# Two graph layers on eight cores: inputs stored so that each load reads one contiguous block

## The chip, the cores and the metric

The kernel runs on all eight NeuronCores of one Trainium2 chip. The rows of the batch are shared out, two to a core, and no core talks to another. The metric is the device time of the slowest core, in microseconds (us). Arranging the inputs in the host's memory before the launch is not part of it.

## What is computed

`x` is 16 x 512 x 256 (batch, nodes, features) and `adj` 512 x 512, all in float32. A graph layer and a gated graph layer follow one another, each behind a layer norm and with a residual:

```python
h = jnp.maximum(_layernorm(x), 0.0)
x = x + (einsum('nm,bmd->bnd', adj, h) @ l0_weight + l0_bias)
h = h0 = jnp.maximum(_layernorm(x), 0.0)
for _ in range(3):
    a = einsum('nm,bmd->bnd', adj, h)
    av = concatenate([a, a], axis=-1)         # both adjacencies are adj
    z = sigmoid(lin(av, w3) + lin(h, u3))
    r = sigmoid(lin(av, w4) + lin(h, u3))
    hv = tanh(lin(av, w5) + lin(r * h, u5))
    h = (1.0 - z) * h + z * hv
x = x + h
```

## The kernel before

A core holds two rows of the batch, 0 and 1. A row is 512 nodes x 256 features, kept as 128 partitions x 4 node tiles x 256 (`xs`). The adjacency lies transposed as 128 partitions x 4 tiles x 512 (`adj_raw`, which shares the buffer `staging`). Every product is made in three passes of float32r pieces: each operand is split into a high part (a copy by ScalarE) and a low part (a subtraction by VectorE or GpSimd, called POOL here), and TensorE adds high-high, low-high and high-low in PSUM.

All loads are issued by SyncE (SP) on one queue, in an order written out by hand. Each has a semaphore of its own:

```python
load_x(0, 0)      # row 0, node tiles 0 and 1
load_adj(0); load_adj(1)
load_x(0, 1)
load_adj(2); load_adj(3)
load_x(1, 0)
# then the layer-0 weight, load_x(1, 1), the bias row,
# U3, the gate weights W4, W3, W5, then U5 and the gate biases
```

The loads of x and adjacency are 256 KB, 2 KB for each of the 128 partitions. The gate weights (`gate_raw`, 512 KB each, 4 KB a partition) hold two halves which POOL adds (`gate_sum`, L326), as both adjacencies are one. `l0_weight` is stored as `[128, 2, 256]` and loaded whole, so that its DRAM side is one contiguous block already in the kernel before.

The engines follow lists written out by hand. VectorE takes the norm statistics of row 0's first half (`norm_stats`, L725) as soon as it lands, centres it (L742), then waits for the second half, then for row 1. In between lie the low parts of the adjacency (L716) and of the normed rows (L749). ScalarE makes the high parts: `split_adj` (L580) waits for each adjacency tile in turn, with `norm_first` (L594) in between. POOL has the powers for the inverse deviations (L315), low parts (L320, L223), the addition of the bias row to x (`add_bias`, L333) and the gate sums. TensorE runs 20 transposes ahead of the data, then the adjacency products of row 0, of row 1, the projections with `l0_weight` (L422), and then six slots: three steps of the gated layer for each row, in turn. Between slots, the state goes back to node order by small copies within SBUF.

Of the kernel before, what the change touches and what calls it, by code (L numbers as in the profile page):

```python
# [1 line left out]

# [6 lines left out]
CORES = 8  # L27
P = 128
# [3 lines left out]
ACT = mybir.ActivationFunctionType  # L32
EPS = 1e-5


U3, W4, W3, W5, U5, W0 = range(6)

BIAS_Z, BIAS_R, BIAS_V = range(3)


def adjacency_blocks_kernel(nc, x, adj_t, l0_weight, l0_bias, gate_weights, u_weights, gate_biases, out):
    ROWS, _, T, D = x.shape
    N = T * P
    J = D // P
    HALF = T // J
    STEPS = 3
    SLOTS = ROWS * STEPS
    END = SLOTS - 1
    SQUARE = 32
    G = P // SQUARE  # L50
    assert ROWS == 2 and T == 4 and J == 2

    NORMS = 4
    BACKS = SLOTS - 2
# [2 lines left out]
    with ctx:  # L62
# [6 lines left out]
        def banks(name):  # L69
            return [ctx.enter_context(nc.psum_tensor(f"{name}{j}", [P, N], F32)) for j in range(J)]  # L70


        ps_a, ps_z, ps_r, ps_v = banks("ps_a"), banks("ps_z"), banks("ps_r"), banks("ps_v")

        mix_bank = [ps_a, ps_r] + [ps_a] * SLOTS
# [1 line left out]

        ident = sb("ident", [P, P])
        minus_half = sb("minus_half", [P, HALF])


        staging = sb("staging", [P, T, N])
        adj_raw = staging
# [4 lines left out]
        gate_raw = sb("gate_raw", [P, 3, 2, J, D])  # L88
        w_sum = sb("w_sum", [P, 6, J, D])
# [2 lines left out]
        bias_row = sb("bias_row", [P, D])  # L92
        bias_raw = sb("bias_raw", [P, 2, 3, J])
        gate_bias = sb("gate_bias", [P, 3, J])


        def per_row(name, shape, dt=F32):
            return [sb(f"{name}{s}", shape, dt) for s in range(ROWS)]
# [1 line left out]
        xs = per_row("xs", [P, T, D])  # L100
# [24 lines left out]
        rstd = sb("rstd", [P, NORMS, T])  # L125
        shift = sb("shift", [P, ROWS, T])
        table_probe = sb("table_probe", [P, 1])


        x_loaded = [[sem(f"x_loaded{s}_{b}") for b in range(J)] for s in range(ROWS)]  # L130
        adj_loaded = [sem(f"adj_loaded{k}") for k in range(T)]
# [33 lines left out]
        def half(b):  # L165
            return slice(b * HALF, (b + 1) * HALF)

# [10 lines left out]

        def mixed_parts(q, part, j):


            to = part[q % 2][:, j, :]
            to = to.rearrange("p (t g q) -> p g t q", g=G, t=T) if q < ROWS else by_quadrant(to)
            return to, by_quadrant(mix_bank[q][j][:])
# [17 lines left out]
        def landed_square(e, g):  # L202
            return landed[quadrant(g), e * N // G * J:(e + 1) * N // G * J]

        first_squares = squares.rearrange("p (e j n) -> p e j n", e=G, j=J)
        first_landed = landed.rearrange("p (j n) -> p j n", j=J)

# [13 lines left out]
            engine.tensor_tensor(w_lo[:, w], w_sum[:, w], w_hi[:, w].bitcast(F32),  # L223
                                 ALU.subtract).then_inc(w_lo_ready[w], 1)

        PIECES = 2
        last_bank = [ps_v, ps_z]

# [5 lines left out]
        @block.sync  # L236
        def _(sp):
            def load_x(s, b):
                sp.dma_start(xs[s][:, half(b), :], x[s, :, half(b), :]).then_inc(x_loaded[s][b], 16)

            def load_adj(k):
                sp.dma_start(adj_raw[:, k, :], adj_t[:, k, :]).then_inc(adj_loaded[k], 16)  # L242

            load_x(0, 0)
            load_adj(0)
            load_adj(1)
            load_x(0, 1)
            load_adj(2)
            load_adj(3)
            load_x(1, 0)  # L250
            sp.dma_start(w_sum[:, W0], l0_weight).then_inc(w_loaded[W0], 16)
            load_x(1, 1)
            sp.dma_start(bias_row[:], l0_bias.partition_broadcast(P)).then_inc(bias_row_loaded, 16)
            for w, g in ((W4, 1), (W3, 0), (W5, 2)):
                if w == W4:
                    sp.dma_start(w_sum[:, U3], u_weights[:, 0]).then_inc(w_loaded[U3], 16)
                sp.dma_start(gate_raw[:, g], gate_weights[:, g]).then_inc(w_loaded[w], 16)
            sp.dma_start(w_sum[:, U5], u_weights[:, 1]).then_inc(w_loaded[U5], 16)
            sp.dma_start(bias_raw[:], gate_biases).then_inc(gate_bias_loaded, 16)

            def move_state(c):
                sp.wait_ge(state_squared, c + 1)
                if c == 0:

                    sp.wait_ge(h_init, ROWS * J)
                else:

                    sp.wait_ge(nat_lo_ready, T * (4 + c))
                for e in range(G):
                    for g in (e, (e + 1) % G, (e - 1) % G):  # L270
                        sp.dma_start(landed_square(e, g), state_square(e, g)).then_inc(near_moved[c], 16)

            def move_x2(s, quadrants):

                by_place = x2_squares[s].rearrange("p (e j n) -> p e j n", e=G, j=J)
                sp.wait_ge(x2_squared, s + 1)
                for g in quadrants:
                    for e in range(G):
                        sp.dma_start(outs[s][quadrant(e), :, tile(g)],
                                     by_place[quadrant(g), e, :, :]).then_inc(x2_moved[s], 16)  # L280


            sp.wait_ge(first_squared, 1)
            for g in range(G):
                for e in (g, (g + 1) % G, (g - 1) % G):
                    sp.dma_start(first_landed[quadrant(e), :, tile(g)],
                                 first_squares[quadrant(g), e, :, :]).then_inc(first_near_moved, 16)


            for c in range(BACKS):  # L290
                move_state(c)
                move_x2(c // 2, range(c % 2 * G // 2, (c % 2 + 1) * G // 2))


            for j in range(J):
                sp.wait_ge(out_ready, j + 1)
                sp.dma_start(out[0, j], outs[0][:, j, :]).then_inc(out_stored, 16)
            for i in range(PIECES):
                for j in range(J):
                    sp.wait_ge(out_ready, J + i * J + j + 1)  # L300
                    sp.dma_start(out[1, j, :, piece(i)], outs[1][:, j, piece(i)]).then_inc(out_stored, 16)
            sp.wait_ge(out_stored, 16 * (J + PIECES * J))

        @block.gpsimd
        def _(pool):
# [53 lines left out]
            pool.wait_ge(gate_bias_loaded, 16)  # L359
            pool.tensor_tensor(gate_bias[:], bias_raw[:, 0], bias_raw[:, 1], ALU.add).then_inc(gate_bias_ready, 1)  # L360


            pool.wait_ge(first_squared, 1)
            for g in range(G):
                e = (g + 2) % G
# [16 lines left out]
        def _(pe):  # L382
# [32 lines left out]
                pe.wait_ge(w_lo_ready[w], 1)  # L415

            def project(s, t, k, i):


                to = proj_bank[s][t // HALF][:, (t % HALF) * D:(t % HALF + 1) * D]  # L420
                rows, columns = ((a_hi, w_hi), (a_lo, w_hi), (a_hi, w_lo))[i]
                return pe.matmul(to, rows[s][:, k, tile(t)], columns[:, W0, k, :],  # L422
                                 start=(k == 0 and i == HIHI and t % HALF == 0),
                                 stop=(k == J - 1 and i == LOHI and t % HALF == HALF - 1), skip_group_check=True)
# [95 lines left out]
                        for j in range(J):  # L520
                            weighted(last_bank[i][j], U5, j, rh_hi, rh_lo, False, True, piece(i)).then_inc(v_done, 1)


            WARM_TURNS = 20
            pe.wait_ge(ident_ready, 1)
            for _ in range(WARM_TURNS):
                pe.transpose(ps_v[0][:, 0:P], ident[:], ident[:])


            for b in range(J):  # L530
                nodes = range(b * HALF, (b + 1) * HALF)
# [4 lines left out]
                for j in range(J):  # L536
                    for k in nodes:
                        mm = mix(0, 0, j, k, HILO, start=False, stop=(k == T - 1))
                    if b == J - 1:
                        mm.then_inc(adj_done, 1)  # L540


            def mix_half(b):
                for j in range(J):
# [32 lines left out]
        def _(act):  # L577
# [52 lines left out]
            def slot(c):  # L630
# [52 lines left out]
                if c < SLOTS - 2:  # L683
                    for j in range(J):
                        act.wait_ge(h_new, J * c + j + 1)
                        act.activation(h_hi[s][:, j, :], h[s][:, j, :], ACT.Copy).then_inc(h_hi_ready, 1)


            act.wait_ge(ident_ready, 1)
            act.activation(table_probe[:], ident[:, 0:1], ACT.Sigmoid)  # L690
# [22 lines left out]
        def _(dve):  # L713
# [108 lines left out]
            def slot(c):  # L822
                s = c % 2
# [43 lines left out]
                if c < END:  # L867
                    for j in range(J):
                        dve.wait_ge(v_ready, J * c + j + 1)
                        dve.tensor_tensor(v[:, j, :], v[:, j, :], z[:, j, :], ALU.mult).then_inc(zv_ready, 1)  # L870
                    for j in range(J):
                        dve.wait_ge(zv_ready, J * c + j + 1)
                        dve.wait_ge(keep_ready, J * c + j + 1)
                        dve.tensor_tensor(h[s][:, j, :], v[:, j, :], keep[:, j, :], ALU.subtract).then_inc(h_new, 1)
                    if c == 0:
                        split_state(1, 1)
                    if c < BACKS:
                        squares_of_state(c)
                        split_state(c + 2, s)
                else:  # L880

                    for j in range(J):
                        dve.wait_ge(x2_moved[1], 16 * G * G)
                        dve.wait_ge(keep_ready, J * c + j + 1)
                        dve.tensor_tensor(rest[:, j, :], outs[1][:, j, :], keep[:, j, :],
                                          ALU.subtract).then_inc(rest_ready, 1)

                    def last_product(i, j):
                        dve.wait_ge(v_ready, J * c + i * J + j + 1)
                        dve.tensor_tensor(v[:, j, piece(i)], v[:, j, piece(i)], z[:, j, piece(i)],  # L890
                                          ALU.mult).then_inc(zv_ready, 1)

                    def last_sum(i, j):
                        dve.wait_ge(zv_ready, J * c + i * J + j + 1)
                        dve.wait_ge(rest_ready, j + 1)
                        dve.tensor_tensor(outs[1][:, j, piece(i)], v[:, j, piece(i)], rest[:, j, piece(i)],
                                          ALU.add).then_inc(out_ready, 1)


                    last_product(0, 0)  # L900
                    last_product(0, 1)
                    last_sum(0, 0)
                    last_product(1, 0)
                    last_sum(0, 1)
                    last_product(1, 1)
                    last_sum(1, 0)
                    last_sum(1, 1)


            norm_stats(0, 0)  # L910
            norm_var(0, 0)
# [57 lines left out]
            for c in range(SLOTS):  # L969
                slot(c)  # L970


def build_program(in_shapes, out_shape):
    nc = bass.Bass("TRN2", target_bir_lowering=False)
    args = [nc.dram_tensor(name, shape, F32, kind="ExternalInput").ap() for name, shape in in_shapes.items()]
    result = nc.dram_tensor("out", out_shape, F32, kind="ExternalOutput").ap()
    adjacency_blocks_kernel(nc, *args, result)
    return nc


# [32 lines left out]
```

## Time and profile before

| | |
|---|---|
| Median of 3 runs | 162.26 us (162.22 to 162.39) |
| Span of the profiled execution, slowest core (7) | 160.2 us |
| Between that span and the median of the runs | 2.1 us |
| Spans of the eight cores | 157.4 (core 6) to 160.2 us; core 0 159.7 us |
| TensorE busy on core 7 | 146.9 us, 92% of the span |
| VectorE, ScalarE, POOL busy | 114.7, 76.6, 34.9 us |
| HBM read, written by a core | 4.59 MB, 1.05 MB |

The times in the rows below are microseconds from the first instruction of the core's span. Instructions are named by the line of the kernel and by the tiles that they write and read. A DMA is listed under SPq at its issue; its landing is the time at which the last of its parts has reported.

### The profile page before, as it was taken

How to read it: one execution, taken by the hardware profiler on the slowest of the kernel's cores; microseconds unless marked ns; L12 is line 12 of the kernel's file. 1: busy time of each engine (PE TensorE's matmuls, PEld its weight loads, DVE VectorE, ACT ScalarE, POOL GpSimd, SP SyncE). 2: the span in 40 equal slices, each digit the busy share in tenths (PEclk: the TensorE clock that was granted, in tenths of full speed). 3: DMA queues.
4: the chain of work that ended last, by engine and by line, in shares of the span. 5: the costliest groups of instructions: out<-in, count | busy, mean ns of one | idle time of the engine just before them, and what ended most of it. 6: DMA issues, size and time to landing. Idle time of an engine off the chain costs nothing.

```text
span 160.2 us, 2547 instructions; the slowest of 8 cores (157.4 to 160.2 us)
## 1 busy us (share of the span) xinstructions
PE 146.9 (92%) x652; PEld 119.3 (74%) x652; DVE 114.7 (72%) x228; ACT 76.6 (48%) x138; POOL 34.9 (22%) x53
## 2 busy tenths in 40 slices
PE   5559999767999999999999999999999999999990
PEld 5437797636788888788888788888878888887890
DVE  0368989999478969678585886729676396544884
ACT  3156522651159566366434764248642395133831
POOL 1138691891725000400040000400004000000000
PEclk9965999995699999999999999999999999999998
DMA  4899800000002200312012110221102211012003
GB/s 116 178 223 323 297 16 0 0 2 0 2 0 58 62 17 0 82 50 56 13 33 73 43 51 4 49 61 53 35 0 59 56 45 41 0 53 80 4 0 131
DMA packets 9646, 9.48 MB, mean 59 GB/s; under 512 B 2272, under 2 KB 7264, under 8 KB 9632
## 3 DMA queue, kind: packets, MB, share of 16 engines
q1 hardware_dynamic: 8992, 8.66, 19.2%
q0 software_dynamic: 640, 0.66, 1.7%
q8 instruction: 6, 0.10, 0.2%
q14 instruction: 8, 0.07, 0.1%
HBM read 4.59 MB, written 1.05 MB: 35 GB/s over the span
## 4 chain that ended last, share of the span: by engine, by line
PE 74%; DVE 7%; issue 7%; DMA 6%; SPq 2%; ACT 1%; DVEq 1%; POOL 0%; ACTq 0%; POOLq 0%
PE ps_a L398 22%; PE ps_z L408 7%; PE ps_z L407 7%; PE ps_z L409 7%; PE ps_v L408 6%; PE ps_v L407 6%; PE ps_v L409 6%; DMA xs<-x 6%; PE ps_r L408 4%; PE ps_r L407 3%; PE ps_r L409 3%; DVE stats L725 2%; DVE xn L762 1%; SPq L242 1%; DVE nat_lo L771 1%
## 5 line engine op out<-in xcount | busy, mean ns | idle before, releaser
L378 POOL DMA_DIRECT2D staging<-staging x16 | 7.9, 499 | 64.1 <-DVE staging L818 64.1
L398 PE MATMUL ps_a<-adj_hi,nat_hi 128*128 128x512 f32 x56 | 17.6, 437 | 3.8 <-ACT nat_hi L594 3.8
L398 PE MATMUL ps_a<-adj_hi,nat_lo 128*128 128x512 f32 x56 | 18.1, 441 | 2.4 <-DVE nat_lo L771 2.4
L608 ACT ACTIVATE a_hi<-ps_a 128x512 fp32r<-128x512 f32 x14 | 8.3, 598 | 24.4 <-PE ps_a L398 24.4
L779 DVE TENSOR_TENSOR a_lo<-ps_a,a_hi 128x512 fp32r<-128x512 f32 x14 | 9.5, 685 | 12.6 <-ACT a_hi L608 12.6
L398 PE MATMUL ps_a<-adj_lo,nat_hi 128*128 128x512 f32 x56 | 17.2, 434 | 0.0
L398 PEld LDWEIGHTS ps_a<-adj_hi,nat_hi 128*128 128x128 f32 x56 | 11.7, 213 | 6.7 <-issue 4.0
L398 PEld LDWEIGHTS ps_a<-adj_hi,nat_lo 128*128 128x128 f32 x56 | 11.6, 210 | 6.6 <-issue 4.0
L846 DVE TENSOR_TENSOR r<-ps_r,hu 128x512 f32<-128x512 f32 x12 | 8.3, 692 | 9.1 <-PE ps_r L409 9.1
L398 PEld LDWEIGHTS ps_a<-adj_lo,nat_hi 128*128 128x128 f32 x56 | 12.0, 214 | 3.1
L647 ACT ACTIVATE r<-r,gate_bias 128x512 f32<-128x512 f32 x12 | 8.5, 724 | 11.5 <-DVE r L846 11.5
L870 DVE TENSOR_TENSOR v<-v,z 128x512 f32<-128x512 f32 x10 | 6.9, 693 | 9.4 <-ACT v L673 9.4
L673 ACT ACTIVATE v<-ps_v,gate_bias 128x512 f32<-128x512 f32 x10 | 6.9, 690 | 11.8 <-PE ps_v L409 11.8
L408 PE MATMUL ps_z<-a_lo,w_hi 128*128 128x512 f32 (+1 forms) x28 | 10.6, 380 | 0.0
L407 PE MATMUL ps_z<-a_hi,w_hi 128*128 128x512 f32 (+1 forms) x28 | 10.6, 378 | 0.0
L409 PE MATMUL ps_z<-a_hi,w_lo 128*128 128x512 f32 (+1 forms) x28 | 10.6, 378 | 0.0
L407 PE MATMUL ps_z<-h_hi,w_hi 128*128 128x512 f32 x24 | 9.5, 397 | 0.0
L408 PE MATMUL ps_r<-a_lo,w_hi 128*128 128x512 f32 x24 | 9.5, 397 | 0.0
L408 PE MATMUL ps_z<-h_lo,w_hi 128*128 128x512 f32 x24 | 9.5, 396 | 0.0
L409 PE MATMUL ps_z<-h_hi,w_lo 128*128 128x512 f32 x24 | 9.5, 395 | 0.0
L407 PE MATMUL ps_r<-a_hi,w_hi 128*128 128x512 f32 x24 | 9.5, 394 | 0.0
L409 PE MATMUL ps_r<-a_hi,w_lo 128*128 128x512 f32 x24 | 9.4, 394 | 0.0
(107 smaller groups left out, 352.6 us busy)
## 6 DMA issues: line engine op xcount, KB each, us to landing
staging<-staging SPq DMA_DIRECT2D x60, 32.0 KB, 1.9
gate_raw<-gate_weights SPq DMA_DIRECT2D x3, 512.0 KB, 9.7
xs<-x SPq DMA_DIRECT2D x4, 256.0 KB, 7.9
staging<-adj_t SPq DMA_DIRECT2D x4, 256.0 KB, 6.7
outs<-xs SPq DMA_DIRECT2D x32, 32.0 KB, 1.9
staging<-staging POOLq DMA_DIRECT2D x20, 32.0 KB, 1.8
w_sum<-u_weights SPq DMA_DIRECT2D x2, 256.0 KB, 10.0
out<-outs SPq DMA_DIRECT2D x2, 256.0 KB, 2.0
```

Of the source, the lines that this page charges most:

```text
L378: pool.dma_start(landed_square(e, (e + 2) % G), state_square(e, (e + 2) % G)).then_inc(opposite_moved[c], 16)
L398: return pe.matmul(mix_bank[q][j][:], rows[s][:, k, tile(j)], columns[:, k, :], start=start, stop=stop, skip_group_check=True)
L407: pe.matmul(to, whi, hi[:, k, nodes], start=(start and k == 0), stop=False, skip_group_check=True)
L408: pe.matmul(to, whi, lo[:, k, nodes], start=False, stop=False, skip_group_check=True)
L409: mm = pe.matmul(to, wlo, hi[:, k, nodes], start=False, stop=(stop and k == J - 1), skip_group_check=True)
L608: act.activation(to, sums, ACT.Copy).then_inc(a_hi_ready, 1)
L647: act.activation(r[:, j, :], r[:, j, :], ACT.Sigmoid, bias=gate_bias[:, BIAS_R, j:j + 1]).then_inc(r_ready, 1)
L673: act.activation(v[:, j, :], ps_v[j][:], ACT.Tanh, bias=gate_bias[:, BIAS_V, j:j + 1]).then_inc(v_ready, 1)
L725: ins = dve.bn_stats(stats[:, k, t, :], (xs, x2)[k // 2][k % 2][:, t, :])
L779: dve.tensor_tensor(to, sums, high.bitcast(F32), ALU.subtract).then_inc(a_lo_ready, 1)
L846: dve.tensor_tensor(r[:, j, :], ps_r[j][:], hu[:, j, :], ALU.add).then_inc(r_sum_ready, 1)
L870: dve.tensor_tensor(v[:, j, :], v[:, j, :], z[:, j, :], ALU.mult).then_inc(zv_ready, 1)
```

## The change

The inputs that are loaded in pieces get the piece as their first dimension. `x` becomes `[row, half, partition, tile, feature]` instead of `[row, partition, tile, feature]`; a half was read as 2 KB runs 4 KB apart. `adj_t` becomes `[tile, partition, node]`, where 2 KB runs were 8 KB apart. `gate_weights` becomes `[gate, partition, ...]`, where 4 KB runs were 12 KB apart, and `u_weights` `[which, partition, ...]`, where 2 KB runs were 4 KB apart. The loads keep their sizes, order, targets and semaphores. `l0_weight`, `l0_bias`, `gate_biases` and the output are as before, and so is every instruction of the other engines. Blank lines go, so line numbers shift.

```diff
-    ROWS, _, T, D = x.shape
+    ROWS, J, _, HALF, D = x.shape
+    T = J * HALF
     N = T * P
-    J = D // P
-    HALF = T // J
...
             def load_x(s, b):
-                sp.dma_start(xs[s][:, half(b), :], x[s, :, half(b), :]).then_inc(x_loaded[s][b], 16)
+                sp.dma_start(xs[s][:, half(b), :], x[s, b]).then_inc(x_loaded[s][b], 16)
             def load_adj(k):
-                sp.dma_start(adj_raw[:, k, :], adj_t[:, k, :]).then_inc(adj_loaded[k], 16)
+                sp.dma_start(adj_raw[:, k, :], adj_t[k]).then_inc(adj_loaded[k], 16)
...
                 if w == W4:
-                    sp.dma_start(w_sum[:, U3], u_weights[:, 0]).then_inc(w_loaded[U3], 16)
-                sp.dma_start(gate_raw[:, g], gate_weights[:, g]).then_inc(w_loaded[w], 16)
-            sp.dma_start(w_sum[:, U5], u_weights[:, 1]).then_inc(w_loaded[U5], 16)
+                    sp.dma_start(w_sum[:, U3], u_weights[0]).then_inc(w_loaded[U3], 16)
+                sp.dma_start(gate_raw[:, g], gate_weights[g]).then_inc(w_loaded[w], 16)
+            sp.dma_start(w_sum[:, U5], u_weights[1]).then_inc(w_loaded[U5], 16)
...
-        "adj_t": np.asarray(adj).reshape(4, P // 4, T, P, T).transpose(3, 4, 0, 2, 1).reshape(P, T, N),
+        "adj_t": np.asarray(adj).reshape(4, P // 4, T, P, T).transpose(4, 3, 0, 2, 1).reshape(T, P, N),
-        "gate_weights": np.stack(gates, axis=1),
-        "u_weights": np.stack([tiled(L1_gnn_u3_w), tiled(L1_gnn_u5_w)], axis=1),
+        "gate_weights": np.stack(gates),
+        "u_weights": np.stack([tiled(L1_gnn_u3_w), tiled(L1_gnn_u5_w)]),
...
-    in_maps = [{"x": np.ascontiguousarray(x[c * rows:(c + 1) * rows].reshape(rows, P, T, D)), **shared}
-               for c in range(CORES)]
+    halves = x.reshape(B, P, J, T // J, D).transpose(0, 2, 1, 3, 4)
+    in_maps = [{"x": np.ascontiguousarray(halves[c * rows:(c + 1) * rows]), **shared} for c in range(CORES)]
```

## Rows read from the trace of the kernel before

**Rows 1.** the page, rate of the DMA in 40 slices of 4 us

```profile
GB/s 116 178 223 323 297 16 0 0 2 0 2 0 58 62 17 0 82 50 56 13 33 73 43 51 4 49 61 53 35 0 59 56 45 41 0 53 80 4 0 131
```

**Rows 2.** stretch, busy us of engines (instructions), clock, DMA share, GB/s; core 7

```profile
44.00:160.20 116.20, 112.23 (x504) 91.21 (x502) 81.70 (x149) 59.59 (x107) 11.31 (x22) 1.00 0.15 42
```

**Rows 3.** the chain in order of time, its first load (start, us)

```profile
3.86 9.03 DMA xs<-x
```

**Rows 4.** VectorE in order of time, two waits for x (brackets: idle before)

```profile
9.24 0.75 DVE L725 BATCH_NORM_STATS2 stats<-xs 128x6 f32<-128x256 f32 x2 [3.45 <-DMA xs<-x]
...
12.98 0.75 DVE L725 BATCH_NORM_STATS2 stats<-xs 128x6 f32<-128x256 f32 x2 [0.30 <-DMA xs<-x]
```

**Rows 5.** SP's issues in order of time, core 7 (start, us)

```profile
1.06 0.39 SPq L239 DMA_DIRECT2D xs<-x  x1
1.52 0.89 SPq L242 DMA_DIRECT2D staging<-adj_t  x2
2.44 0.43 SPq L239 DMA_DIRECT2D xs<-x  x1
2.92 0.90 SPq L242 DMA_DIRECT2D staging<-adj_t  x2
3.86 0.80 SPq L239 DMA_DIRECT2D xs<-x  x1
4.70 0.76 SPq L251 DMA_DIRECT2D w_sum<-l_weight  x1
```

**Rows 6.** DMA issues one by one, core 7, same order (last: us to landing)

```profile
xs<-x SPq DMA_DIRECT2D x1, 256.0 KB, 2.7
...
staging<-adj_t SPq DMA_DIRECT2D x1, 256.0 KB, 5.0
...
staging<-adj_t SPq DMA_DIRECT2D x1, 256.0 KB, 6.5
...
xs<-x SPq DMA_DIRECT2D x1, 256.0 KB, 6.7
...
staging<-adj_t SPq DMA_DIRECT2D x1, 256.0 KB, 6.9
...
staging<-adj_t SPq DMA_DIRECT2D x1, 256.0 KB, 8.5
...
xs<-x SPq DMA_DIRECT2D x1, 256.0 KB, 9.0
...
w_sum<-l_weight SPq DMA_DIRECT2D x1, 256.0 KB, 9.6
```

**Rows 7.** SP's issues in order of time, core 0

```profile
2.91 0.91 SPq L242 DMA_DIRECT2D staging<-adj_t  x2
...
3.86 1.90 SPq L239 DMA_DIRECT2D xs<-x  x1
...
5.80 0.66 SPq L251 DMA_DIRECT2D w_sum<-l_weight  x1
```

**Rows 8.** DMA issues one by one, core 0, same order

```profile
staging<-adj_t SPq DMA_DIRECT2D x1, 256.0 KB, 7.8
...
xs<-x SPq DMA_DIRECT2D x1, 256.0 KB, 8.2
...
w_sum<-l_weight SPq DMA_DIRECT2D x1, 256.0 KB, 6.9
```

**Rows 9.** the page, packets of all DMA by size

```profile
DMA packets 9646, 9.48 MB, mean 59 GB/s; under 512 B 2272, under 2 KB 7264, under 8 KB 9632
```

**Rows 10.** busy time by stretch, core 7, 4 to 6 us

```profile
4.00:6.00 2.00, 2.00 (x12) 1.83 (x10) 1.58 (x7) 0.00 (x0) 0.61 (x1) 1.00 0.61 101
```

**Rows 11.** POOL in order of time, the first sum of a gate

```profile
22.31 1.47 POOL L326 TENSOR_TENSOR w_sum<-gate_raw 128x512 f32<-128x512 f32 x1
```

**Rows 12.** busy time from 36 to 44 us, core 7 and then core 6

```profile
36.00:44.00 8.00, 7.06 (x19) 5.56 (x19) 5.76 (x16) 1.12 (x2) 3.44 (x5) 0.57 0.00 1
...
36.00:44.00 8.00, 7.86 (x34) 6.39 (x35) 7.78 (x18) 3.07 (x6) 3.72 (x4) 1.00 0.00 1
```

## The prediction

> **What bounds the kernel now.** I read the head of the page first, then the stretches, then the chain, then the queue of loads one by one. The stretch from 44 us to the end holds 112.23 us of matmuls in 116.20 us [rows 2]: that part is at the tensor engine's pace, it reads nothing that the change touches, and I cost it at nothing. All loads of inputs lie in the first five slices of the page (each 4 us), and there the rate is only 116, 178 and 223 GB/s before it reaches 323 [rows 1]. So the change can act only on the first 22 us, and it reaches the end only through what waits for a load there.
>
> The chain of waits says what that is: after six issues by SP it runs for 9.03 us through the load of the first half of row 1, and then through VectorE [rows 3]. VectorE's own list gives the price: it stands idle 3.45 us for the second half of row 0 and 0.30 us for the first half of row 1, 3.75 us together; the first wait began when its work had run out, at 9.24 - 3.45 = 5.8 us [rows 4]. Behind these waits VectorE has work nearly all the time until the long products start near 37 us, so an earlier landing moves what follows by about as much, up to those 3.75 us. A gain beyond that needs work to be removed, and the change removes none.
>
> Now the loads themselves. A landing is the issue time plus the time to landing. On core 7, the slowest [rows 5, 6]: first half of row 0 at 1.06 + 2.7 = 3.8 us; adjacency 0 at 1.52 + 5.0 = 6.5; adjacency 1, issued 0.45 later, at 1.97 + 6.5 = 8.5; second half of row 0 at 2.44 + 6.7 = 9.1; adjacency 2 at 2.92 + 6.9 = 9.8; adjacency 3 at 3.39 + 8.5 = 11.9; first half of row 1 at 3.86 + 9.0 = 12.9; the layer-0 weight at 4.70 + 9.6 = 14.3. The steps between landings are 2.7, 2.0, 0.6, 0.7, 2.1, 1.0 and 1.4 us, all for 256 KB. On core 0 adjacency 2 lands at 2.91 + 7.8 = 10.7 and the first half of row 1 at 3.86 + 8.2 = 12.1: two loads in 1.4 us, 0.7 each. The layer-0 weight then comes at 5.80 + 6.9 = 12.7, a step of 0.6 [rows 7, 8].
>
> **The change, part by part.** *Descriptors.* Every load before reads runs of 2 KB per partition (4 KB for the gates). If the block is contiguous, the runs could in principle become larger. The kernel has a control: the layer-0 weight is one contiguous block already. The page counts 9632 - 7264 = 2368 packets of 2 to 8 KB [rows 9]. Eleven input loads of 256 KB at 128 runs are 1408, three gates at 128 are 384, two whole stores 256, and the 20 copies that POOL issues leave 320, 16 each: the sum is 2368 only if the contiguous weight too is cut into 128 runs. So I cost the descriptors at nothing: same number, same sizes, before and after.
>
> *Issue.* SP's issue of the contiguous weight takes 0.76 us beside 0.80 us for the strided load ahead of it [rows 5]. The bounds are -0.04 and +0.04 us an issue. Only the six issues up to row 1 can matter, and the loads land five to nine us after issue, so they queue behind each other and not behind SP. I take nothing. The order of the queue is unchanged, nothing is moved past another queue, and no wait is added.
>
> *Where the bytes lie.* This is what is left: 2 KB runs spaced 4 KB (x, two weights), 8 KB (adjacency) or 4 KB runs spaced 12 KB (gates) become adjacent. Is spacing what makes the loads slow? For it: the three largest steps on core 7, 2.7, 2.0 and 2.1, are all adjacency, the one with the widest 2 KB spacing. Against it: adjacency 2 on the same core took 0.7, and on core 0 adjacency 3 and the half of row 1 took 0.7 each, the same as the contiguous weight's 0.6 there [rows 7, 8]. 256 KB in 0.7 us is some 370 GB/s, whereas core 7 at 4 to 6 us moved 101 GB/s with its DMA engines busy 61% [rows 10]. And contiguity gave no protection: the contiguous weight took 1.4 us on core 7, twice the full-rate step. The slow stretches come and go with time and core. I therefore take zero as the likeliest value, with these ends. The best: every load at 0.7. Then the second half of row 0 lands at 3.8 + 3 x 0.7 = 5.9 us, 0.1 us behind VectorE's last work, row 1 at 8.0 is fully covered by the 3.4 us of work between the waits, and 3.75 - 0.1 = 3.6 us are gained. The worst is the rate of the contiguous weight on core 7, 1.4, for all six loads up to row 1: 8.4 us instead of 9.1, which would still be a gain; against the x halves beside it (0.6 and 1.0, mean 0.8) it is 0.6 worse a load. On core 0 it is not worse at all [rows 7, 8].
>
> The Trainium skill, "DMA: Bandwidth & Descriptors", section "Latency and other measured facts", has a rule for this change rather than against it: row pitches of large powers of two slow a load, and the remedy named is a contiguous tile. Its measured cases begin at a pitch of 512 KiB, and ours are 4 to 12 KB; the trace agrees only half, since the 8 KB pitch is once slow (2.7) and once at full rate (0.7). By that rule the sum would be that of the second rival below; by the rows it is zero.
>
> *Weights and gates.* All of them have landed when the rate falls to 16 GB/s in the slice that begins at 20 us [rows 1], and POOL first adds a gate at 22.31 us [rows 11], behind its additions of the bias row, which wait for VectorE. These two us cover the weights. If they slipped by more, POOL's sum, and behind it the split of that weight, would be late. Costed at nothing either way.
>
> **The sum.** Span 160.2 us and 2.1 us around it make 162.3, and the median of the runs is 162.26. Sum of the edits: 0 + 0 + 0. Forecast 162.2 us.
>
> **The rivals.**
>
> *First, the forecast: spacing does not matter.* 162.0 to 162.5 us. It fails if the adjacency steps shrink together on all cores. Chance 0.45. A sentence beside it: the Trainium skill's "HBM Reference", section "Specifications (TRN2)", says that two cores share a memory domain; stalls made by a neighbour would remain, and no row here separates the neighbours.
>
> *Second, spacing is what stalls the adjacency.* Over the full-rate 0.7 the adjacency loads 0 and 1 cost 2.0 + 1.3 = 3.3 us on core 7, ahead of the 3.45 us wait. If all of it goes, the time is 159.0; the outer end, with everything at 0.7, is 162.3 - 3.6 = 158.7. As half of the strided steps are at full rate already, I price it at half, 1.7 us: 160.6 us. Chance 0.28.
>
> *Third, slower: adjacent runs meet in memory.* The 16 DMA engines work side by side, and with contiguous blocks their reads lie closer together. If that costs each load what the contiguous weight cost on core 7 beside its x neighbours, 0.6 us, and on core 0 nothing, the mean is 0.3; for the five loads behind the first up to the first half of row 1 that matter to VectorE (three of them before the long wait) it is 0.9 to 1.5 us: 163.2 us at the lower price. It decides from 0.1 us a load on, as three loads then pass 0.3 us to VectorE's wait. Against it stands that the weight on core 0 showed nothing. Chance 0.17.
>
> *Fourth, landings as before, but the clock of TensorE on the slowest core falls otherwise.* From 36 to 44 us core 7 was granted 0.57 of full speed and started 19 matmuls, core 6 was granted 1.00 and started 34 [rows 12]; full speed is 2.4 GHz, so core 7 spent most of the stretch at 1.2. Their spans are 160.2 and 157.4 us. Fifteen matmuls are 15 x 112.23 / 504 = 3.3 us [rows 2], part of it a later start. The slowest core is the one that has had the longest half-speed stretch, and a slightly shifted start can lengthen or shorten it. I give it 0.10, half to each side, 161.5 or 162.8 us.
>
> **How the numbers follow.** A measurement of this kernel tells 0.2%, 0.3 us, from no change. Of the first case 0.08 falls outside that band, 0.05 below and 0.03 above. Same: 0.45 - 0.08 = 0.37. Faster: 0.28 + 0.05 from the clock case + 0.05: 0.38. Slower: 0.17 + 0.05 + 0.03: 0.25. The likeliest case alone has 162.0 to 162.5. The range holds it, the second rival at half price and the cheap end of the third: 160.5 to 163.2 us.
>
> **What would show it.** Right: 9646 packets as before; the steps of adjacency 0 and 1 again near 2 us on most cores, the same rates in the first slices; VectorE's wait for the second half of row 0 near 3.4 us. Second rival: that wait at 1.7 us or less, and the second and third slices over 250 GB/s. Third: the wait above 4 us, row 1 landing after 13.5 us. Wrong altogether: a changed packet count or an issue time that moves by more than 0.1 us, since then the contiguous form reaches the descriptor generator differently than the layer-0 weight suggests.

## The result, and the profile after

The changed kernel takes 160.91 us (median, 160.79 to 160.99) beside 162.31 us (162.22 to 162.39) for the kernel before: a ratio of 0.9924, 95% interval 0.9902 to 0.9946. That is 1.4 us less. It lies in the range, and near the second rival (160.6), not near the forecast of no change (162.2). At times the four cores of one half of the chip run slower through a whole execution: such runs are left out of the ratios and mean spans below, but the trace of adj_only is of one (its cores 0 to 3), so of it only the part ahead of the long products is read.

The profiled execution has a span of 159.1 us on its slowest core, core 3. The packet line of the page is that of [rows 9], to the packet. The rate of the DMA in slices of 4 us, against [rows 1], is higher in the second and third slice (200 and 287 beside 178 and 223 GB/s). Over the eight cores only the third holds: the means are 187 and 294 GB/s, beside 200 and 250 before.

```profile
GB/s 112 200 287 280 275 6 0 0 2 0 2 0 74 31 33 0 80 52 50 21 50 65 45 43 4 64 54 50 33 0 66 55 40 41 0 67 66 4 0 132
```

By stretch, core 3, against [rows 10] and [rows 2]; the columns are as there. From 4 to 6 us it moves 188 GB/s instead of 101, but this is a difference between cores and not a gain: the same core 3 moved 147 before, and the mean over the cores went from 146 to 133. The part behind 44 us has the same pace, 110.34 / 495 = 0.22 us a matmul:

```profile
4.00:6.00 2.00, 2.00 (x12) 2.00 (x10) 1.65 (x7) 0.63 (x1) 0.33 (x1) 1.00 1.30 188
...
44.00:159.10 115.10, 110.34 (x495) 89.27 (x493) 80.88 (x148) 58.25 (x105) 10.32 (x21) 1.00 0.16 42
```

SP's issues in order of time, core 3, against [rows 5]. The load of row 1's first half is issued in 0.43 us, where core 7 took 0.80 and core 0 1.90 [rows 5, 7]:

```profile
1.07 0.39 SPq L204 DMA_DIRECT2D xs<-x  x1
1.51 0.89 SPq L207 DMA_DIRECT2D staging<-adj_t  x2
2.44 0.43 SPq L204 DMA_DIRECT2D xs<-x  x1
2.92 0.90 SPq L207 DMA_DIRECT2D staging<-adj_t  x2
3.86 0.43 SPq L204 DMA_DIRECT2D xs<-x  x1
4.33 0.43 SPq L216 DMA_DIRECT2D w_sum<-l_weight  x1
```

The same issues one by one, core 3, the last column the time to landing, against [rows 6]:

```profile
xs<-x SPq DMA_DIRECT2D x1, 256.0 KB, 3.0
...
staging<-adj_t SPq DMA_DIRECT2D x1, 256.0 KB, 3.3
...
staging<-adj_t SPq DMA_DIRECT2D x1, 256.0 KB, 5.8
...
xs<-x SPq DMA_DIRECT2D x1, 256.0 KB, 6.2
...
staging<-adj_t SPq DMA_DIRECT2D x1, 256.0 KB, 6.7
...
staging<-adj_t SPq DMA_DIRECT2D x1, 256.0 KB, 6.4
...
xs<-x SPq DMA_DIRECT2D x1, 256.0 KB, 7.4
...
w_sum<-l_weight SPq DMA_DIRECT2D x1, 256.0 KB, 7.8
```

Issue plus landing gives 4.1 us for row 0's first half, then 4.8 and 7.8 (adjacency 0 and 1), 8.6 (row 0's second half), 9.6 and 9.8 (adjacency 2 and 3), 11.3 (row 1's first half), 12.1 (layer-0 weight). Before, core 7 had 3.8, 6.5, 8.5, 9.1, 9.8, 11.9, 12.9, 14.3. Adjacency 0 has lost its stall and adjacency 1 has a larger one, so that the second half of row 0 gains little. The gain stands behind it: 1.6 us for row 1's first half. In the means over the eight cores, adjacency 0 went from 6.2 to 4.8 us, adjacency 1 from 7.7 to 7.5, row 0's second half from 8.6 to 9.0, and row 1's first half from 12.5 to 11.3.

VectorE in order of time, core 3, its three starts on x, against [rows 4]. The reader is to see the end of each line: the wait for the second half is still 2.63 us, and the third line has no wait at all. Before, the third start waited on six of the eight cores, 0.9 us in the mean; now it waits on none:

```profile
4.14 0.75 DVE L681 BATCH_NORM_STATS2 stats<-xs 128x6 f32<-128x256 f32 x2 [4.14 <-DMA xs<-x]
...
8.71 0.75 DVE L681 BATCH_NORM_STATS2 stats<-xs 128x6 f32<-128x256 f32 x2 [2.63 <-DMA xs<-x]
...
11.93 0.74 DVE L681 BATCH_NORM_STATS2 stats<-xs 128x6 f32<-128x256 f32 x2
```

ScalarE's waits show the same. On core 3 it stood idle for adjacency 2 and 3, in the kernel before:

```profile
11.36 1.25 ACT L580 ACTIVATE adj_hi<-staging 128x512 fp32r<-128x512 f32 x2 [2.72 <-DMA staging<-adj_t]
```

and in the changed kernel:

```profile
7.89 0.63 ACT L537 ACTIVATE adj_hi<-staging 128x512 fp32r<-128x512 f32 x1 [2.34 <-DMA staging<-adj_t]
...
9.74 1.15 ACT L537 ACTIVATE adj_hi<-staging 128x512 fp32r<-128x512 f32 x2 [0.42 <-DMA staging<-adj_t]
```

2.72 us have become 0.42, though adjacency 1 now costs ScalarE 2.34 us. What this brings at the end of the prologue is seen on VectorE's four low parts of the second norm (`norm_rest`), the last work ahead of the long products. The kernel before, core 7:

```profile
31.63 5.19 DVE L771 SCALAR_TENSOR_TENSOR nat_lo<-xn,nat_hi 128x256 fp32r<-128x256 f32 x4
```

The changed kernel, core 3:

```profile
30.65 5.20 DVE L727 SCALAR_TENSOR_TENSOR nat_lo<-xn,nat_hi 128x256 fp32r<-128x256 f32 x4
```

They end at 36.8 and 35.85 us. I call this instant the front and what follows it the rest. The slowest core before was 36.8 + 123.4 us, after it is 35.85 + 123.25: nearly the whole difference is front. Over the eight cores of each profile the front went from 36.64 to 36.13 us in the mean, and the rest from 122.43 to 122.22.

The chain in order of time, its longest pieces up to 24 us, against [rows 3]. The load that it hangs on is now row 0's second half. Behind it the chain spends 2.5 us at VectorE and then runs through TensorE's products of both rows and the projections:

```profile
2.44 6.18 DMA xs<-x
9.06 0.41 DVE stats L681
9.72 0.69 issue
10.65 0.38 DVE nat_lo L705
11.17 5.86 PE ps_a L359 x20
17.03 3.15 PE ps_r L359 x12
20.17 2.83 PE ps_z L382 x24
```

Which load the chain hangs on differs from core to core. Before, it was row 1's first half on five cores, adjacency 1 on two and row 0's second half on one. In the changed kernel row 1's half is on no core's chain: six cores hang on row 0's second half and two on adjacency 1.

On core 3, TensorE runs at 0.79 of full speed from 8 to 16 us, that is partly at 1.2 GHz, after idling 2.77 us ahead of its first product:

```profile
8.00:16.00 8.00, 6.31 (x21) 4.62 (x22) 7.18 (x20) 4.41 (x9) 5.53 (x5) 0.79 0.92 283
```

### The profile page after: what moved, and what is told of

Its sections match the earlier page's. It is cut to its first block, busy times and chain, and to the rows that moved or that the text cites. A ratio compares the mean times of both kernels' runs of the same rounds, so it can differ in the third digit from the quotient of the medians.

```text
span 159.1 us, 2547 instructions; the slowest of 8 cores (157.4 to 159.1 us)
## 1 busy us (share of the span) xinstructions
PE 145.3 (91%) x652; PEld 117.2 (74%) x652; DVE 115.2 (72%) x228; ACT 76.1 (48%) x138; POOL 34.9 (22%) x53
## 2 busy tenths in 40 slices
DMA packets 9646, 9.48 MB, mean 60 GB/s; under 512 B 2272, under 2 KB 7264, under 8 KB 9632
## 4 chain that ended last, share of the span: by engine, by line
PE 69%; DVE 8%; SPq 7%; issue 6%; DMA 5%; ACT 3%; DVEq 1%; ACTq 0%
PE ps_a L359 21%; PE ps_z L368 6%; PE ps_z L369 6%; PE ps_z L370 6%; SPq L250 6%; PE ps_v L369 5%; PE ps_v L368 5%; PE ps_v L370 5%; DMA xs<-x 4%; PE ps_r L368 3%; PE ps_r L369 3%; PE ps_r L370 3%; DVE xn L718 2%; PE ps_r L359 2%; PE ps_z L382 2%
## 5 line engine op out<-in xcount | busy, mean ns | idle before, releaser
L359 PE MATMUL ps_a<-adj_hi,nat_hi 128*128 128x512 f32 x56 | 16.8, 422 | 2.8 <-ACT nat_hi L551 2.8
L735 DVE TENSOR_TENSOR a_lo<-ps_a,a_hi 128x512 fp32r<-128x512 f32 x14 | 9.5, 685 | 11.3 <-ACT a_hi L565 11.3
L359 PE MATMUL ps_a<-adj_lo,nat_hi 128*128 128x512 f32 x56 | 15.6, 400 | 0.0
L359 PEld LDWEIGHTS ps_a<-adj_hi,nat_hi 128*128 128x128 f32 x56 | 10.8, 196 | 5.6 <-issue 3.1
L359 PEld LDWEIGHTS ps_a<-adj_lo,nat_hi 128*128 128x128 f32 x56 | 10.9, 195 | 2.7
```

Of the source, the lines that this page charges most:

```text
L359: return pe.matmul(mix_bank[q][j][:], rows[s][:, k, tile(j)], columns[:, k, :], start=start, stop=stop, skip_group_check=True)
L735: dve.tensor_tensor(to, sums, high.bitcast(F32), ALU.subtract).then_inc(a_lo_ready, 1)
```

## The experiments

Each was timed in several rounds, with the kernel before on the same chip. The kernel before differs between groups by about a microsecond, so only ratios and differences within one group are compared. The means quoted in two expectations are over all runs, so they differ a little from the table. Since the slowest of eight cores is a matter of luck in one execution, I also use the mean of the eight spans, as a difference to the kernel before in the same group.

| Kernel | Slowest core, ratio (95% interval) | Mean of the cores' spans, us to before | Front, mean of 8 cores, us |
|---|---|---|---|
| before | 1 | 0 | 36.64 |
| changed | 0.9924 (0.9902 to 0.9946) | | 36.13 |
| adj_only | 0.9988 (0.9935 to 1.004) | -0.81 | 35.62 |
| x_only | 1.0012 (0.9971 to 1.0053) | -0.19 | 36.66 |
| weights_only | 0.9958 (0.9904 to 1.0012) | -0.30 | 36.94 |
| swap_after | 0.9973 (0.9933 to 1.0013) | -0.75 | 35.93 |
| after_again | 0.9924 (0.9905 to 0.9943) | -1.32 | 35.32 |
| warm_before | 0.9968 (0.9945 to 0.9991) | -0.44 | 36.65 |
| warm_after | 0.9893 (0.9866 to 0.992) | -1.80 | 35.62 |
| adj_pitch10 | 0.9944 (0.9921 to 0.9966) | -1.24 | 35.43 |
| adj_only_again | 0.9924 (0.9886 to 0.9961) | -1.49 | 35.99 |
| adj_pitch16 | 0.9959 (0.9938 to 0.9981) | -0.52 | 36.80 |
| warm32_after | 0.9829 (0.9791 to 0.9868) | -2.29 | 35.49 |
| warm_swap_after | 0.9877 (0.9844 to 0.991) | -1.64 | 36.00 |

The groups are the three fours in this order, behind the first two lines. The standard error of a mean difference is 0.1 to 0.2 us. The fronts and the landings come from one traced execution of each kernel; between four traces of the changed loads in their order (changed, after_again, warm_after, warm32_after) the front is 35.32 to 36.13 us, and between four traces with the adjacency as before (before, x_only, weights_only, warm_before) 36.64 to 36.94.

**The adjacency alone (adj_only, and adj_only_again).**

```diff
-                sp.dma_start(adj_raw[:, k, :], adj_t[:, k, :])
+                sp.dma_start(adj_raw[:, k, :], adj_t[k])
-        .transpose(3, 4, 0, 2, 1).reshape(P, T, N)
+        .transpose(4, 3, 0, 2, 1).reshape(T, P, N)
```

> The kernel before with only the adjacency stored tile by tile. Theory A (the wide spacing of the adjacency is what the loads paid for): most of the gain of the whole change, 0.7 to 1.4 us of 1.4, a ratio of 0.991 to 0.996; adjacency 0 lands at 4.5 to 5 us instead of 5.3 to 7.3, row 1's first half at about 11.3 us instead of 12 to 13, and VectorE's third wait for x is gone on all cores. Rival B (it is x whose layout matters, as its halves are what VectorE waits for): ratio 1.000, landings as before. Rival C (neither; the landings differ by chance from core to core and the clock of the slowest core fell less): ratio within 0.998 to 1.002 for this part and for each of the others.

> The adjacency alone once more, beside the wider pitch on one chip. Theory A: mean over cores of the span 0.9 to 1.3 us under before, row 1's first half landing near 11 us; x and the weights add nothing that shows, so the ratio is that of the whole change, 0.991 to 0.994. If x adds to it (adjacency 0 landed at 4.8 us with both and at 5.6 with the adjacency alone), the ratio is 0.994 to 0.998.

The first time the ratio did not tell, on a chip whose runs of the kernel before scattered from 160.8 to 163.2 us. It missed the expected 0.991 to 0.996. The mean of the spans did tell, -0.81 us, and the second time both did: 0.9924 and -1.49 us. The two differ by more than their scatter, so the size of the gain is known only roughly. Row 1's first half lands at 10.9 and 11.4 us in the mean over cores, beside 12.5 before, and it is on the chain of one core and of none. Adjacency 0 landed at 5.6 and 5.5 us, later than the 4.5 to 5 expected and than the 4.8 with x changed too; this difference shows nowhere in the front. VectorE, slowest core of adj_only, shows the third start on x without a wait even where the second half of row 0 came as late as 9.1 us:

```profile
9.14 0.75 DVE L725 BATCH_NORM_STATS2 stats<-xs 128x6 f32<-128x256 f32 x2 [1.62 <-DMA xs<-x]
...
12.39 0.75 DVE L725 BATCH_NORM_STATS2 stats<-xs 128x6 f32<-128x256 f32 x2
```

**x alone (x_only).**

```diff
-                sp.dma_start(xs[s][:, half(b), :], x[s, :, half(b), :])
+                sp.dma_start(xs[s][:, half(b), :], x[s, b])
```

> The kernel before with only x stored half by half. Theory A: ratio 0.998 to 1.001, adjacency 0 still lands at 5.3 to 7.3 us and row 1's first half at 12 us or later. Rival B: 0.991 to 0.994, with the second half of row 0 or the first of row 1 landing a microsecond earlier.

1.0012, and a front of 36.66 us as before. Row 1's first half lands at 12.5 us and is on the chain of six cores. On six of eight cores VectorE still waits for row 1 (0.43 to 1.97 us); on core 7:

```profile
13.31 0.76 DVE L724 BATCH_NORM_STATS2 stats<-xs 128x6 f32<-128x256 f32 x2 [1.85 <-DMA xs<-x]
```

SP's issue of that load still stretches on seven of eight cores, on the slowest to 1.85 us:

```profile
3.86 1.85 SPq L238 DMA_DIRECT2D xs<-x  x1
```

**The weights alone (weights_only).**

```diff
-                sp.dma_start(gate_raw[:, g], gate_weights[:, g])
+                sp.dma_start(gate_raw[:, g], gate_weights[g])
```

(and `u_weights` in the same way.)

> The kernel before with only the gate and u weights stored one by one. All theories: ratio 0.999 to 1.001, as the weights land two us before their first use; under rival C this is also a measure of how much a change that touches nothing early moves the slowest core. If instead it is faster by 0.3% or more, the gain of the whole change comes from where the tensors lie in memory and not from the loads that are waited for.

The front is no earlier, 36.94 us. The ratio of 0.9958 rests on six runs and its interval holds 1. By its expectation, 0.3% or more would have pointed to where the tensors lie in memory. The front and row 1's landing (12.45 us) speak against that, but the ratio by itself does not exclude a small effect.

**The second half of row 0 ahead of adjacency 1 (swap_after).**

```diff
             load_adj(0)
-            load_adj(1)
             load_x(0, 1)
+            load_adj(1)
```

> The changed kernel with the second half of row 0 issued ahead of adjacency 1. In the trace of the changed kernel the third load in the queue (adjacency 1) takes a step of 2 to 3 us on every core, between 4.5 and 8 us. If this stall belongs to the time (or to the place in the queue), it now falls on the half of row 0 and that lands at 7 to 8 us with adjacency 1 near 9; VectorE's second wait falls from about 3.0 us to about 1.5 to 2 and the ratio to before is 0.985 to 0.992. If it belongs to the adjacency's data, the half of row 0 lands near 5.3 us, VectorE's wait for it vanishes, and adjacency 1 lands at about 8.5 us, which ScalarE waits for instead: 0.980 to 0.992.

The third load in the queue took a step of 2.2 us in the mean over cores, now that it is x (adjacency 0 at 4.75, x at 6.90 us); with adjacency 1 in this place it took 2.7 (4.76 to 7.48), and 2.0 in the trace of after_again. So the stall that is left between 4.7 and 7.5 us belongs to the time or the place in the queue, and not to the adjacency's data. VectorE's wait fell, on the slowest core to 1.89 us:

```profile
7.56 0.75 DVE L681 BATCH_NORM_STATS2 stats<-xs 128x6 f32<-128x256 f32 x2 [1.89 <-DMA xs<-x]
```

and ScalarE's for adjacency 1 rose to 3.56:

```profile
8.68 0.63 ACT L537 ACTIVATE adj_hi<-staging 128x512 fp32r<-128x512 f32 x1 [3.56 <-DMA staging<-adj_t]
```

TensorE's first product starts no earlier (9.7 us in the mean, beside 9.0), and the kernel as a whole is about as far under before as the adjacency alone in that group (-0.75 and -0.81 us). Its ratio of 0.9973 is outside both expected ranges: a shorter wait of VectorE for row 0's second half was worth nothing at the end.

**The changed kernel again (after_again).** No edit.

> The changed kernel once more, as the parts one by one gave ratios whose intervals are wide. From the parts: the mean over cores of the span was 158.58 us for the adjacency alone, 159.17 for x alone, 159.49 for the weights alone and 159.49 before. Theory A (the loads land earlier, and what the slowest core makes of it depends on TensorE's clock): mean over cores 158.2 to 158.6, that is 0.9 to 1.3 us under before, and the slowest core only 0.3 to 1.2 us under it. Rival C (chance): mean over cores within 0.3 us of before.

The ratio is the same in another group (to the fourth digit by luck, as its interval is 0.2% to either side), and the mean of the spans is 1.32 us lower: rival C falls.

**Distances of 10 and 16 KB (adj_pitch10, adj_pitch16).** The kernel before with unused tiles between, the runs as far from contiguous as ever:

```diff
-        .reshape(P, T, N),
+        .reshape(P, T, N)[:, [0, 1, 2, 3, 3]],       # 10 KB
...
+        .reshape(P, T, N).repeat(2, axis=1),         # 16 KB, tile k is read at 2 * k
```

> The kernel before with its adjacency at a distance of 10 KB between the 2 KB runs instead of 8 KB (a fifth, unused tile per partition in memory). If it is the power of two that costs, adjacency 0 lands at 4.5 to 5 us and row 1's first half near 11 us, as with the adjacency contiguous, and the mean over cores is about 158.6 us. If it is that the runs are apart at all, landings and mean are those of before, 159.3 to 159.7 us.

> The kernel before with the adjacency's 2 KB runs 16 KB apart, every second tile in memory unused. If the power of two is what costs, and more of it costs more, adjacency 0 lands later than the 6.2 us of before and row 1's first half at 13 us or later, ratio 1.002 to 1.012. If 8 KB is a special distance (four tiles that share it), 16 KB is no slower than before, ratio 0.995 to 1.001.

At 10 KB the gain is almost whole, 0.9944 and -1.24 us beside -1.32 for the changed kernel in the same group, and row 1's first half lands at 11.4 us in the mean. Adjacency 0 lands at 5.6, not at the 4.5 to 5 expected. So contiguity is not what is needed for the gain. At 16 KB that load lands at 12.5 us as before, but adjacency 0 at 5.5 instead of 6.2, and the kernel is 0.4% faster than at 8 KB: more of the power of two is not worse. Where its 0.4% comes from is not shown: in its one trace the front is no earlier than before (36.80 beside 36.64 us). VectorE, slowest core, 10 KB:

```profile
9.37 0.75 DVE L725 BATCH_NORM_STATS2 stats<-xs 128x6 f32<-128x256 f32 x2 [3.35 <-DMA xs<-x]
...
12.76 0.76 DVE L725 BATCH_NORM_STATS2 stats<-xs 128x6 f32<-128x256 f32 x2 [0.53 <-DMA xs<-x]
```

and 16 KB:

```profile
8.67 0.75 DVE L725 BATCH_NORM_STATS2 stats<-xs 128x6 f32<-128x256 f32 x2 [2.73 <-DMA xs<-x]
...
13.02 0.76 DVE L725 BATCH_NORM_STATS2 stats<-xs 128x6 f32<-128x256 f32 x2 [1.48 <-DMA xs<-x]
```

The third start waits 0.53 and 1.48 us. Both edits also make the adjacency's tensor longer and so shift where the later tensors lie; a tensor made longer with the runs still 8 KB apart was not tried, and it stays open how much of the gain at 10 and 16 KB is the distance and how much that shift. The adjacency stored tile by tile changes no size, so its gain (-0.81 and -1.49 us) owes nothing to such a shift.

**TensorE kept busy while it waits (warm_before, warm_after).** In slot 0 TensorE stands idle ahead of products that wait for VectorE's low parts, here on core 7 of the kernel before:

```profile
34.15 0.47 PE L398 MATMUL ps_a<-adj_hi,nat_lo 128*128 128x512 f32 x1 [0.53 <-DVE nat_lo L771]
35.56 0.47 PE L398 MATMUL ps_a<-adj_hi,nat_lo 128*128 128x512 f32 x1 [0.95 <-DVE nat_lo L771]
36.97 0.76 PE L398 MATMUL ps_a<-adj_hi,nat_lo 128*128 128x512 f32 x1 [0.94 <-DVE nat_lo L771]
```

The edit puts nine extra matmuls there, three ahead of each of these (their results are overwritten later). At most 0.27 us of each wait is then left on the slowest core of warm_before.

```diff
+                            if c == 0 and j == 0 and i == LOHI and k > 0:
+                                for _ in range(3):
+                                    pe.matmul(ps_r[0][:], nat_hi[0][:, 0, tile(0)], adj_hi[:, 0, :],
+                                              start=True, stop=True, skip_group_check=True)
```

> The kernel before with nine extra matmuls (results overwritten later) in slot 0, three ahead of each of the three low-high products that wait for VectorE, so that TensorE idles less at 32 to 37 us. If the idle time there is what costs the clock at 36 to 44 us, the stretch is granted 1.00 on nearly all cores, what follows the last low part is 121.4 to 121.8 us instead of 121.4 to 124, and the slowest core gains 0.7 to 2 us: ratio 0.988 to 0.996. If the clock falls for another reason, the ratio is 1.000 to 1.006 (the nine matmuls are 2.1 us of work, of which up to 1 us may delay).

> The changed kernel with the same nine extra matmuls. If the gain of the layout is real and the clock at 36 to 44 us blurs it, this is 0.5 to 1.0 us under the kernel before with the same nine matmuls, with a narrower scatter, and the fastest of all: ratio to before 0.982 to 0.990.

By stretch, slowest core of warm_before, 8 to 16 and 36 to 44 us; the clock is the third number from the end:

```profile
8.00:16.00 8.00, 6.92 (x17) 4.93 (x18) 5.11 (x18) 3.80 (x8) 3.66 (x4) 0.57 0.98 285
36.00:44.00 8.00, 7.48 (x31) 5.67 (x31) 7.78 (x19) 2.13 (x4) 3.43 (x5) 1.00 0.00 1
```

and of warm_after:

```profile
8.00:16.00 8.00, 6.03 (x15) 4.42 (x16) 6.60 (x20) 4.21 (x9) 5.39 (x5) 0.61 1.01 294
36.00:44.00 8.00, 7.75 (x34) 5.97 (x33) 7.78 (x19) 2.45 (x5) 3.43 (x5) 1.00 0.00 1
```

The clock at 36 to 44 us is 1.00, on all eight cores of both. In the changed kernel it was 0.79 on the slowest core and 1.00 on core 1, with 28 and 34 matmuls:

```profile
36.00:44.00 8.00, 8.00 (x28) 6.36 (x29) 6.24 (x18) 2.32 (x4) 3.87 (x5) 0.79 0.00 1
...
36.00:44.00 8.00, 7.85 (x34) 6.38 (x35) 7.78 (x19) 3.06 (x6) 3.71 (x4) 1.00 0.00 1
```

The rest fell from 122.43 to 122.05 us in the mean before, and from 122.22 to 121.87 after the change; the 122.05 missed the expected 121.4 to 121.8, and the ratio of warm_before is just short of the expected 0.988 to 0.996. With less of this noise the layout still gives 0.9893 against 0.9968, and 1.80 - 0.44 = 1.4 us in the mean of the spans. The fronts of the two traces, 36.65 and 35.62 us, hold 1.0 us of it.

**Both ends (warm32_after, warm_swap_after).** The same nine matmuls, with 32 instead of 20 transposes at the start in one and the swap of loads in the other:

```diff
-            WARM_TURNS = 20
+            WARM_TURNS = 32
```

> The changed kernel with the nine extra matmuls and 32 instead of 20 transposes ahead of the data, which run to about 8.5 us while the first product waits for adjacency 1 until 8.2 to 9.2 us. If TensorE at half speed from 9 to 14 us holds VectorE up later on, 0.3 to 0.8 us under the version with nine matmuls alone (ratio 0.983 to 0.988); if VectorE is not held up by it, the same, 0.987 to 0.991.

> The changed kernel with the nine extra matmuls and the second half of row 0 issued ahead of adjacency 1. With the swap alone VectorE's wait for that half fell from 3.0 to 1.1 us in the trace, but ScalarE and TensorE then waited for adjacency 1, and the last low part was ready no earlier (35.9 beside 36.1 us). So: 0.986 to 0.991, no better than the nine matmuls alone. If VectorE's wait were what sets the start of slot 0, 0.978 to 0.984.

The longer warm-up is the fastest of all: 159.50 us beside 162.47, ratio 0.9829. Its slowest core has full clock in both stretches, and 27 matmuls from 8 to 16 us (the last of the transposes among them) where warm_after had 15:

```profile
8.00:16.00 8.00, 6.03 (x27) 4.42 (x26) 7.13 (x20) 4.76 (x9) 5.14 (x5) 1.00 1.00 336
36.00:44.00 8.00, 7.75 (x34) 6.14 (x34) 7.78 (x19) 2.78 (x5) 3.43 (x4) 1.00 0.01 3
```

From 8 to 16 us the clock is 1.00 on all eight cores, and the products of row 0, which lay on the chain of seven cores of warm_after for 5.7 to 8.5 us, lie on none. Yet the front is only 0.1 us earlier (35.49 beside 35.62): with TensorE at full speed the chain runs through VectorE instead. So the expected way, by which a slow TensorE holds VectorE up, is not what the gain is made of. More of it is in the rest, 121.56 us in the mean beside 121.87, with no core above 121.72; why is not shown. The swap on top of the nine matmuls gives nothing: 0.9877.

## Why the prediction was right or wrong

- **What the change can reach.** Right: packets, sizes and the part behind 44 us stayed, and most of the gain is in the front (0.5 of 0.7 us between the mean spans of the two traces, 1.0 of 1.2 between warm_before and warm_after). The price of the waits was read from core 7 alone, where row 1's half cost 0.30 us; over the eight cores it cost 0 to 1.8 us, 0.9 in the mean, and this is what went.
- **Descriptors at nothing.** Right: 9646 packets before and after.
- **Issue at nothing, bounds of 0.04 us.** The sum held, the bounds did not. With the adjacency changed SP issues row 1's load in 0.43 us on all eight cores (seven in adj_only), before it took 0.43 to 1.90. I had read one stretched value as the price of an issue, though [rows 5] have 0.43 us for a load of x just above it. Why it stretches is not shown. Stalls of the loads ahead are not enough: adjacency 1 landed at 7.6 to 8.0 us on six cores of the changed kernel, later than on five of the eight before, and the issue stayed at 0.43. By my own mark (0.1 us) this should have meant another descriptor form, and it didn't: the packets are the same.
- **Where the bytes lie, zero.** This is the step that failed, in "I therefore take zero as the likeliest value". The runs showed 0.8 and 1.5 us for the adjacency's distance alone, and 1.3 us for the whole change. The argument was drawn from loads at full rate among stalled ones, and from the contiguous weight as a control. But a step between two landings tells of everything in flight. That the contiguous weight stalls too was a true reading: its step was 0.6 to 1.4 us by core before and is 0.6 to 3.1 in the changed kernel. What did not follow from it is that the spacing of other loads costs nothing. The argument took all stalls for one kind; a part of them goes with the adjacency's spacing, and a part remains in every layout.
- **The second rival.** Right in sign and cause (the adjacency), and wrong in place. Its size, 1.7 forecast and 1.4 measured, is luck: half of a cost that I let fall on a wait which did not fall. The measured time lies in the range because this rival was priced into it, not because of the forecast. I let the wait for row 0's second half fall by half. It went from 2.9 us in the mean to 3.0 (2.3 to 2.6 in the three other traces of these loads), and the half landed at 8.2 to 9.0 us beside 8.6 before, as the stall moved from adjacency 0 to adjacency 1. What went was the time in adjacency 2 and 3: from the landing of row 0's second half to that of adjacency 3 it took 3.1 us in the mean before, 1.3 after (1.6 with the adjacency alone, 3.3 with x alone), and with it VectorE's third wait and ScalarE's. The signs named for telling the cases apart failed as well: VectorE's wait for the second half spoke for no change, the third slice for the second rival.
- **The third rival, slower.** Nothing of it was seen. (Its upper sum counts five loads behind the first up to row 1; there are six.)
- **The fourth, the clock.** The size was right and the sign open: 121.4 to 123.4 us of rest by core before, 121.4 to 123.25 after. That is 1% on a single core, as much as the change itself. Whether it is also what hid the adjacency's gain from the slowest core the first time was not tested.
- **The rule of the Trainium skill** ("DMA: Bandwidth & Descriptors", section "Latency and other measured facts"), pitches of large powers of two, fared better than my reading of the rows: it gave the second rival. Its remedy of padding went with a gain here too, at a pitch much smaller than its cases (10 KB instead of 8, -1.24 us), with the shift of later tensors not separated. Its reading as the more the worse did not hold from 8 to 16 KB.

## What to carry to other kernels

Loads that are cut out of one tensor by an inner index read it at a fixed distance, and such a distance can stall loads far behind in the same queue; storing the pieces one by one cost nothing on the chip here. Look for the gain at the waits behind the load and not only at the load itself, and price a wait over all cores: the slowest one showed only a small part of this one. A load that stalls for one reason does not show that another reason costs nothing; change one tensor at a time to tell. Where the slowest of eight cores decides and the clock of one engine falls by chance, compare means over cores too, and try keeping that engine busy in its gaps first.

## What the runs showed of the hardware that was not expected

- Runs of 2 KB at distances of 8, 10 and 16 KB and adjacent: row 1's first half landed at 12.5, 11.4, 12.5 and 10.9 to 11.4 us (means over cores), with the same packets.
- A slow stretch that begins between 4.7 and 6.3 us remains in every layout. It takes the load that is third in the queue, be it adjacency or x: steps of 1.3 to 2.7 us in the means over cores, where a full-rate step is 0.7.
- SP's issue of row 1's first half took 0.43 to 2.81 us with the adjacency's runs 8 or 16 KB apart, and 0.43 (once 0.46, once 0.59) in all traces with them adjacent or 10 KB apart.
- TensorE's clock from 36 to 44 us was 0.57 to 1.00 by core, after waits of half a microsecond to one between products; nine matmuls into these gaps made it 1.00 on all cores. Twelve more transposes did the same for 8 to 16 us (0.61 and 1.00 on the slowest cores, 1.00 on all eight with them).
